# Attention with distances as scores: the turning matmul inside the middle batch's values, the first head's maxima in other slots

**Profile.** The page is one execution under the profiler, slowest core; times in us unless marked ns, Lnnn a source line. Parts: engine busy times, 40 slices in busy tenths (PEclk is TensorE's granted clock), DMA queues, the critical chain, the costliest instruction groups (busy, mean ns, idle before and its releaser), DMA issues. The chain is left out here.

```text
span 2644.2 us, 45760 instructions
## 1 busy us (share of the span) xinstructions
PE 2560.0 (97%) x16296; PEld 1693.0 (64%) x16296; DVE 1867.9 (71%) x2687; ACT 1312.8 (50%) x2427; POOL 1923.4 (73%) x1097
## 2 busy tenths in 40 slices
PE   4999999999999999999999999999999999999598
PEld 3888866666666666666666666666666666665375
DVE  5356567787877777777777777778777777770367
ACT  2354455555555555555555555555555555555213
POOL 1022368888888798889878889888788998888204
PEclk9999999999999999999999999999999999999798
DMA  5374565555567655555776555557665555555543
GB/s 188 94 225 161 206 175 114 117 116 117 117 140 180 141 120 113 120 120 117 149 176 144 116 117 124 117 117 149 171 150 116 120 121 116 117 112 108 174 143 127
DMA packets 192059, 361.10 MB, mean 137 GB/s; under 512 B 50402, under 2 KB 71584, under 8 KB 191840
## 3 DMA queue, kind: packets, MB, share of 16 engines
q0 software_dynamic: 55296, 201.35, 37.5%
q1 hardware_dynamic: 136544, 156.90, 18.3%
HBM read 97.48 MB, written 59.24 MB: 59 GB/s over the span
## 5 line engine op out<-in xcount | busy, mean ns | idle before, releaser
L215 DVE SCALAR_TENSOR_TENSOR p_run_max<-p_ring,p_aa_col,p_run_max 128x512 f32<-128x512 f32 x1720 | 1146.7, 742 | 345.9 <-PE p_ring L832 345.8
L940 ACT ACTIVATE p_probs_a<-p_scores 128x512 f32<-128x512 f32 x1536 | 826.4, 598 | 719.1 <-PE p_scores L885 687.6
L885 PE MATMUL p_scores<-p_q_hl,p_k_hl 64*128 64x512 f32 x6144 | 1158.2, 394 | 4.5 <-PEq L257 4.5
L1077 POOL TENSOR_TENSOR p_den_pool<-p_den_pool,p_probs_a 128x1024 f32<-128x1024 f32 x384 | 981.9, 2557 | 23.1
L885 PEld LDWEIGHTS p_scores<-p_q_hl,p_k_hl 64*128 64x128 f32 x6144 | 846.8, 185 | 140.6 <-issue 62.4
L885 PE MATMUL p_scores<-p_q_ext,p_k_ext 64*128 64x512 f32 x2048 | 699.5, 389 | 0.0
L895 PE MATMUL p_out<-p_probs_a,p_v 128*64 128x512 f32 x3072 | 685.8, 595 | 0.0
L832 PE MATMUL p_ring<-p_q_max,p_k_max 64*128 64x512 f32 x1780 | 676.5, 404 | 0.0
L1077 POOL TENSOR_TENSOR p_den_pool<-p_den_pool,p_probs_b 128x1024 f32<-128x1024 f32 x192 | 496.8, 2587 | 9.4
L895 PEld LDWEIGHTS p_out<-p_probs_a,p_v 128*64 128x64 f32 x3072 | 212.0, 137 | 413.4 <-issue 394.1
L1086 POOL DMA_DIRECT2D p_den_dma<-p_probs_a x288 | 252.5, 877 | 225.5 <-ACT p_probs_a L940 68.3
(11 more groups left out here) (129 smaller groups left out, 2032.3 us busy)
## 6 DMA issues: line engine op xcount, KB each, us to landing
p_den_dma<-p_probs_a POOLq DMA_DIRECT2D x320, 512.0 KB, 4.4
p_den_dma<-p_probs_b POOLq DMA_DIRECT2D x64, 512.0 KB, 4.6
q_scratch<-p_qk_st SPq DMA_DIRECT2D x32, 512.0 KB, 2.7
k_scratch<-p_qk_st SPq DMA_DIRECT2D x32, 512.0 KB, 2.7
p_k_hl<-k_scratch SPq DMA_DIRECT2D x32, 512.0 KB
p_q_hl<-q_scratch SPq DMA_DIRECT2D x32, 512.0 KB, 5.1
p_half<-x_in SPq DMA_DIRECT2D x8, 1024.0 KB, 11.4
v_scratch<-p_v_st SPq DMA_DIRECT2D x32, 256.0 KB, 2.2
```

Of the source, the lines that this page charges most:

```text
L215: return nc.vector.scalar_tensor_tensor(out=run_max[:, h, :], in0=scored, scalar=own, in1=run_max[:, h, :], op0=ALU.add, op1=ALU.max)
L885: last = nc.tensor.matmul(scores[:, jt % 2, h, :], weight, moving, start=(term == 0), stop=(term == 3))
L940: nc.scalar.activation(prob(jt)[:, h, :], scores[:, jt % 2, h, :], ACT.Exp, scale=0.25).then_inc(probs_ready, 1)
L1077: nc.gpsimd.tensor_tensor(den_pool[:, slot, :, :], before, prob(jt), ALU.add).then_inc(pool_added, 1)
```

**Old kernel.**

- median of 3 runs: 2645.0 us (2644.93 to 2646.85)
- profiled execution, its own time: 2646.0 us
- its span in the profile: 2644.2 us, granted TensorE clock 0.99 of full speed
- TensorE matmul busy: 2560.0 us, 97% of the span
- TensorE weight load busy: 1693.0 us, 64%
- VectorE busy: 1867.9 us, 71%
- ScalarE busy: 1312.8 us, 50%
- GpSimd busy: 1923.4 us, 73%

**Computes.**

```python
q, k, v = (to_tokens(_conv1x1(fmap, w, gain_in)) for w in (wq, wk, wv))   # (8, 4096, 64)
AA = jnp.sum(q * q, axis=-1)
qk = jnp.einsum('bid,bjd->bij', q, k)
sim = -(AA[:, :, None] + AA[:, None, :] - 2.0 * qk) * scale
attn = jax.nn.softmax(sim, axis=-1)
out = jnp.einsum('bij,bjd->bid', attn, v)
...
x = x + _L0_conv_ref(_gn(x), wq, wk, wv, wo)
x = x + _L1_conv_ref(_gn(x), inhibition_filter)
```

**Change tried.**

`turn(tile + 1)` is called in front of the values' product of block `TURN_JT`, which is 22 - 2 = 20, the last but one of the middle batch, and no longer in front of the last batch's scores. The first head's maxima, the first list of each pair in `MAX_SLOTS`, stand at slots 2 and 8 in place of 4 and 9, and the last of them one slot later. The number of matmuls, the ring's order and the other engines' programs are the same.

```diff
-MAX_SLOTS = {11: ((4, 9, 14, 19, 25, 31, 37, 43, 48, 52), (0, 5, 10, 15, 21, 27, 33, 39, 45, 50)),
-             10: ((4, 9, 14, 19, 25, 31, 37, 42, 47), (0, 5, 10, 15, 21, 27, 33, 39, 44))}
+TURN_JT = BATCHES[LAST][0] - 2
+
+
+MAX_SLOTS = {11: ((2, 8, 14, 19, 25, 31, 37, 43, 48, 53), (0, 5, 10, 15, 21, 27, 33, 39, 45, 50)),
+             10: ((2, 8, 14, 19, 25, 31, 37, 42, 48), (0, 5, 10, 15, 21, 27, 33, 39, 44))}
...
                     for b, (first, blocks) in enumerate(BATCHES):
-                        if b == LAST:
-                            turn(tile + 1)
...
                         for jt in range(first, first + blocks):
+                            if jt == TURN_JT:
+                                turn(tile + 1)
                             times_v(tile, jt)
```

**Predicted.** TensorE's time per attention batch was taken as the bound, with only waits inside scores to win. 9 us less from first and middle batches and 2 us more for breaking the values' stream gave about 7 us less, 2638 us (2624 to 2653).

**Outcome.** Run time stayed within half a per cent, down by 0.14%.

| | before | after |
|---|---|---|
| median of 22 runs each | 2647.2 us | 2643.6 us |
| ratio | | 0.9986, 95% interval 0.998 to 0.9992 |
| profiled execution, its span | 2644.2 us | 2641.5 us |
| TensorE matmul busy | 2560.0 us (97%) | 2555.9 us (97%) |
| VectorE idle ahead of the reduced maxima (`p_r_row`) | 121.4 us | 74.3 us |

The kernel became faster by 0.14%: some 3.6 us, half of the 7 us that were forecast and inside the stated range. Of the outcomes that the forecast set apart it is "within 0.2%".

What follows compares the result with a forecast made beforehand.

Steps and rivals of the forecast that it cites:

- within 0.2%: Whole kernel: the outcome that the time stays within 0.2% of the kernel before, chance 0.30.
- The bound: Attention tiles: TensorE's time for a batch sets the end; a batch shrinks only where TensorE waits inside its scores.
- The mechanism on VectorE: Middle batch's scores: first head's maximum two places earlier ends VectorE's 0.17 us idle, returning three ring banks about 0.17 us sooner.
- The size: Scores of first and middle batches: most of 0.23 us lateness goes, about 0.15 us each, 9 us over 30 tiles.
- The way to the other side: First block's last score moves back 0.23 us; if ScalarE paces the batches, 22 us added, 2667 us (chance of slower 0.20).
- The last batch: Its end waits on ScalarE, 0.24 us at TensorE's weight load; gains next to nothing, though VectorE starts it earlier.
- The turning matmul: Moved ahead two blocks of values, input still ready by some 1.7 us; breaking the stream may cost 0.05 us a tile.
- faster: Whole kernel: the outcome that the changed kernel is faster, beyond the band within 0.2%, chance 0.50.

**Why the gain was half of the forecast.**

The time fell by 0.14% (ratio 0.9986, 0.998 to 0.9992), 3.6 us by the medians, from 2647.2 to 2643.6 us; 2638 us were forecast, 7 us less than the 2645.0 us of the three runs at hand. The main cause of the small gain: the earlier maxima took the wait for the ring of PSUM banks away, and in doing so pushed ScalarE's first exponential back by one place, so that the scores now wait for ScalarE at two places where they did not before. (A place is one step of a batch's scores, one matmul of each head, 0.228 us; places are counted from 0, as the slots are. "Late" is a start behind that steady pace.) With ScalarE's exponentials cut to 384 of 512 columns, and the accumulating DMAs carrying half the bytes so that their chain does not take over, the same change took 16.8 us off the attention stage (2106.9 to 2090.1 us); with full exponentials it took off 3.5 us (2118.3 to 2114.7 us).

- *The bound was read rightly.* TensorE's matmuls set the end, and only waits inside the scores could be won, the forecast said. The stretches in which the three batches' probabilities are multiplied with the values stayed at 9.59, 9.80 and 8.73 us; the gain lies in the scores alone.
- *The mechanism on VectorE was right.* The forecast took the 0.17 us that VectorE stood idle ahead of its second maximum for the cause of late ring banks. It is gone: 20 maxima run in 13.29 us without a break. The matmul that found its bank released only 0.15 us before it, in place 15, now finds it released 0.36 us before; the last maximum of the first head, 0.05 us before, now 0.43 us. VectorE's pace follows from the same row, (13.29 - 0.74) / 19 = 0.66 us a maximum, where each shows 0.74 us. The Trainium skill's "Perfetto Trace Analysis" (Optimizing Scalar/DVE Operations) says that an instruction's profiled latency overlaps in part with the next one; the trace agrees.
- *The size was the step that failed.* The forecast had most of the scores' lateness go, 0.15 us in each of the first and middle batches. They gained 0.041 and 0.026 us, 2 us in 30 tiles in place of 9. The lateness was not the ring's alone: the score banks, which ScalarE frees, stood close behind. The first head's first maximum, now in place 2 and no longer in 4, moves the last score of its first block back by a place, ScalarE starts 0.22 us later (1.45 us after the first score, 1.23 before), and the second head's third block, which found its bank free 0.33 us ahead, finds it free 0.09 us ahead: it loses 0.07 us there, 0.06 us at place 20 and, as before, 0.1 us at place 44. At the end it is 0.32 us late, where it was 0.35 us. The first head did come down from 0.28 to 0.09 us, but the values' first product waits for both: it starts 0.32 us after the second head's last matmul, before and after.
- *The way to the other side was named and half right.* The forecast had ScalarE's later start as its strongest rival, 22 us slower if ScalarE paced all batches. It does not pace them: two exponentials take it 1.09 us and a block's five places 1.14 us, so it catches up from block to block, and its delay took back most of the gain and not more.
- *The last batch* was to gain next to nothing, since its last pair waits for ScalarE. It does so still (0.25 us, after 0.24), yet its stretch fell by 0.049 us, 1.5 us in 30 tiles, nearly half of the gain. With the new slots alone it fell from 11.942 to 11.904 us, and with the moved matmul too to 11.893. The traces show how, though no run tests it: ScalarE starts on a block 0.42 us after the first head's last score of it, in both kernels, and near the end the first head is 0.02 us ahead of the steady pace where it was 0.02 us late; so the last pair's wait ends sooner, and the pair is 0.17 and 0.18 us late where it was 0.22 and 0.24. The wait of 0.1 us at place 44 is not there in this batch, whose ten blocks lie otherwise (the nearest such bank, at place 45, is free 0.29 us ahead).
- *The turning matmul* was put down with 0.05 us a tile, 2 us in all, for breaking the stream of values; no row showed that term. It costs the same in either place: 9.804 us for the middle batch's values with it, before and after. Its input was ready in time, as forecast: VectorE still waited 2.35 us for its result. Moved alone it changed nothing (ratio 0.9996, 0.9986 to 1.0005; attention stage 2118.6 us against 2118.3).

That half of the forecast came out is in part luck. The terms were 9 us less, nothing for the last batch and 2 us more; the stretches show 2 us less, 1.5 us less and nothing, so the errors partly made up for each other. The stated range, 2624 to 2653 us, held the unchanged kernel's 2647.2 us too, and the measured 0.14% lies in the band "within 0.2%", to which the forecast gave 0.30, and not in "faster", to which it gave 0.50.

What stays open: whether a set of slots exists that starts both VectorE and ScalarE early was not tried.

**What to carry to other kernels.**

Where two engines feed on one stream of matmuls, a place given to one is a place taken from the other: before moving work forward for the engine that waits, look at when the other one starts and how long its buffers have been free when they are needed. Here a buffer released 0.33 us ahead of its use became a wait when the move cost 0.23 us. And a stretch that is shortened shows the next limit: measure it in the trace, stretch by stretch, since whole times that scatter by 10 us, as these did, hide it.

**What the runs showed that was not expected.**

The accumulating DMAs of the denominators stand close to the limit. When short exponentials made the changed kernel's score stretches some 0.2 us shorter, their chain fell behind in some tiles: ScalarE waited up to 5.2 us for the reuse of a block's probabilities, TensorE 4.1 us for ScalarE, and the runs of that kernel spread from 2637.7 to 2661.4 us. After the longest of these stalls TensorE's clock fell too. Each line below is a window of that trace: its bounds and length in us, the busy time (and number of instructions) of TensorE's matmuls, TensorE's weight loads, VectorE, ScalarE and GpSimd, the granted clock, the DMA share and GB/s.

```profile
1412.00:1418.60 6.60, 2.62 (x20) 2.21 (x20) 2.82 (x4) 1.64 (x4) 5.64 (x3) 0.98 0.42 82
1418.60:1425.40 6.80, 5.93 (x20) 3.18 (x22) 2.91 (x4) 2.62 (x6) 5.90 (x4) 0.52 0.39 77
1425.40:1434.00 8.60, 8.60 (x42) 2.87 (x40) 4.01 (x2) 0.00 (x0) 7.26 (x6) 1.00 0.47 124
```

TensorE was busy 2.62 of 6.60 us in the first window, and in the next the granted clock was 0.52, near the lower of its two levels, 1.2 GHz of 2.4. TensorE's two waits for ScalarE in that score stretch, 2.34 and 4.12 us, come to 6.5 us, and the stretch was 8.7 us over the median; so the stalls cost more than their own length. With half the bytes in these DMAs the clock stayed up through the tiles, and four runs lay within 2 us.
